# A vision-tower block on one core: the first image's patch embedding ahead of the weight setup, and hand-ordered first and last three turns

## The diff under test

The constants of the embedding (`wtok`, `btok`) get a semaphore of their own and are loaded first, then the first two tiles of the first image's patches, then all other constants. TensorE and VectorE run the first image's embedding before their setup; TensorE's wait for the finished setup moves to the first `qk` of the first image, and ScalarE and GpSimd wait for the memsets (`setup_vec` 1) instead of the whole setup. One setup product moves from a bank of the ring `front` to a score bank. The turns -2 to 0 and 31 to 33 no longer run the common body: on each of the five engines two new functions, `opening` and `closing`, list their parts in an order of their own. The instructions are otherwise the same. Shown are the loads, the setup, TensorE's two lists and the first part of VectorE's; the lists of the other engines are of the same kind.

```diff
@@ -172,15 +172,15 @@
             return ctx.enter_context(nc.semaphore(name))
 
 
-        consts = []
-
-        def const(name, dram, dt=fp32):
+        first_consts, consts = [], []
+
+        def const(name, dram, dt=fp32, first=False):
             t = sb(name, list(dram.shape), dt)
-            consts.append((t[:], dram))
+            (first_consts if first else consts).append((t[:], dram))
             return t
 
-        wtok_s = const("wtok_s", wtok)
-        btok_s = const("btok_s", btok)
+        wtok_s = const("wtok_s", wtok, first=True)
+        btok_s = const("btok_s", btok, first=True)
         bout_s = const("bout_s", bout)
         bx_s = const("bx_s", bx)
         temp_s = const("temp_s", temp)
...
@@ -372,10 +373,12 @@
 
             return slice(0, HEADS if t < NT - 1 else HEADS // 2)
 
-        def over_images(body):
-
-            for n in range(-2, BATCH + 2):
+        def over_images(opening, body, closing):
+
+            opening()
+            for n in range(1, BATCH - 1):
                 body(Turn(n))
+            closing()
 
         def two_back(img, s):
 
@@ -399,11 +402,17 @@
 
                 sp.nop(nofuse=True)
 
+            for t, dram in first_consts:
+                sp.dma_start(t, dram).then_inc(first_in, 16)
+            for t in range(2):
+                sp.dma_start(patches[t][:], xt[0][:, :, cols_of(t)]).then_inc(patches_in[t], 16)
             for t, dram in consts:
                 sp.dma_start(t, dram).then_inc(consts_in, 16)
 
             def load(G, t):
 
+                if G.index() == 0 and t < 2:
+                    return
                 prior = (G, t - 2) if t >= 2 else (G.back(1), t + 2)
                 if prior[0].exists():
                     sp.wait_ge(*front.holds("tok", *prior))
...
@@ -547,24 +621,25 @@
 
                 pe.nop(nofuse=True)
 
-            pe.wait_ge(consts_in, 16 * len(consts))
-            pe.wait_ge(setup_vec, 2)
-
-            for c in range(EC):
+            pe.wait_ge(first_in, 16 * len(first_consts))
+
+            def setup():
+                pe.wait_ge(consts_in, 16 * len(consts))
+                pe.wait_ge(setup_vec, 2)
+
+                for c in range(EC):
+                    for p in C4:
+                        last = mm(score_banks[c][:, p * P:(p + 1) * P], wxT_s[:, p, c * P:(c + 1) * P],
+                                  wslice_s, start=True, stop=True)
                 for p in C4:
-                    last = mm(score_banks[c][:, p * P:(p + 1) * P], wxT_s[:, p, c * P:(c + 1) * P],
-                              wslice_s, start=True, stop=True)
-            for p in C4:
-                last = mm(score_banks[2][:, p * P:(p + 1) * P], bxrep[:, p, :], wslice_s,
-                          start=True, stop=True)
-
-            mm(front.banks[0][:, 0:P], wqT2_s, wkT2_s, start=True, stop=True)
-            for p in C4:
-                last = mm(rest.banks[p // 2][:, (p % 2) * E:(p % 2 + 1) * E], wvT2_s, wout2_s[:, p, :],
-                          start=True, stop=True)
-            last.then_inc(setup_pe, 1)
-            pe.wait_ge(setup_vec, 3)
-            pe.wait_ge(setup_act, 1)
+                    last = mm(score_banks[2][:, p * P:(p + 1) * P], bxrep[:, p, :], wslice_s,
+                              start=True, stop=True)
+
+                mm(score_banks[3][:, 0:P], wqT2_s, wkT2_s, start=True, stop=True)
+                for p in C4:
+                    last = mm(rest.banks[p // 2][:, (p % 2) * E:(p % 2 + 1) * E], wvT2_s, wout2_s[:, p, :],
+                              start=True, stop=True)
+                last.then_inc(setup_pe, 1)
 
             def split_product(out_, lhs, rhs, first=True, last=True):
 
@@ -672,6 +747,10 @@
             def qk(turn, img, which, p):
                 h_, l_ = zT_h[img.turn()], zT_l[img.turn()]
                 base = {"q": 0, "k": INNER}[which]
+                if img.index() == 0 and p == 0:
+                    pe.wait_ge(setup_vec, 3)
+                    pe.wait_ge(setup_act, 1)
+                    take_wait()
                 bank_ = empty(front, which, p, turn)
                 cols = slice(base + p * P, base + (p + 1) * P)
                 for c in range(EC):
...
@@ -939,7 +1018,160 @@
                     tokens(turn, A, 0)
                     tokens(turn, A, 1)
 
-            over_images(body)
+            def opening():
+                a, b, c = [Turn(n) for n in (-2, -1, 0)]
+                first, second, third = [Image(n) for n in (0, 1, 2)]
+                tok(a, first, 0)
+                tok(a, first, 1)
+                tok(a, first, 2)
+                tok(a, first, 3)
+                setup()
+                norms(a, first)
+                gram(b, first, 0)
+                gram(b, first, 1)
+                qk(b, first, "q", 0)
+                tok(b, second, 0)
+                gram(b, first, 2)
+                gram(b, first, 3)
+                tok(b, second, 1)
+                qk(b, first, "k", 0)
+                tok(b, second, 2)
+                tok(b, second, 3)
+                qk(b, first, "k", 1)
+                qk(b, first, "q", 1)
+                qk(b, first, "q", 2)
+                score_step(first, 0)
+                norms(b, second)
+                score_step(first, 1)
+                score_step(first, 2)
+                score_step(first, 3)
+                gram(c, second, 0)
+                gram(c, second, 1)
+                qk(c, first, "k", 2)
+                vals(c, first, 0)
+                score_step(first, 4)
+                score_step(first, 5)
+                vals(c, first, 1)
+                vals(c, first, 2)
+                score_step(first, 6)
+                qk(c, first, "q", 3)
+                score_step(first, 7)
+                vals(c, first, 3)
+                qk(c, first, "k", 3)
+                score_step(first, 8)
+                qk(c, second, "q", 0)
+                pv(c, first, 0)
+                score_step(first, 9)
+                tok(c, third, 0)
+                gram(c, second, 2)
+                gram(c, second, 3)
+                score_step(first, 10)
+                tok(c, third, 1)
+                score_step(first, 11)
+                qk(c, second, "k", 0)
+                score_step(first, 12)
+                pv(c, first, 1)
+                tok(c, third, 2)
+                tok(c, third, 3)
+                score_step(first, 13)
+                qk(c, second, "k", 1)
+                qk(c, second, "q", 1)
+                pv(c, first, 2)
+                score_step(second, 0)
+                score_step(second, 1)
+                score_step(second, 2)
+                qk(c, second, "q", 2)
+                norms(c, third)
+
+            def closing():
+                a, b, c = [Turn(n) for n in (BATCH - 1, BATCH, BATCH + 1)]
+                before, pre, last = [Image(n) for n in (BATCH - 3, BATCH - 2, BATCH - 1)]
+                qk(a, last, "k", 2)
+                token_tr(a, before)
+                score_step(last, 3)
+                token_q(a, before)
+                score_step(last, 4)
+                token_scores(a, before)
+                pv(a, pre, 3)
+                vals(a, last, 0)
+                attn_tr(a, before)
+                vals(a, last, 1)
+                blend(a, before)
+                vals(a, last, 2)
+                mixes(a, before, 0)
+                score_step(last, 5)
+                mixes(a, before, 1)
+                score_step(last, 6)
+                qk(a, last, "q", 3)
+                outputs(a, before, 0)
+                outputs(a, before, 1)
+                outputs(a, before, 2)
+                outputs(a, before, 3)
+                score_step(last, 7)
+                proj(a, pre, 0)
+                proj(a, pre, 1)
+                proj(a, pre, 2)
+                proj(a, pre, 3)
+                vals(a, last, 3)
+                qk(a, last, "k", 3)
+                pv(a, last, 0)
+                score_step(last, 8)
+                score_step(last, 9)
+                pv(a, last, 1)
+                score_step(last, 10)
...
+                outputs(c, last, 3)
+
+            over_images(opening, body, closing)
 
 
         @block.scalar
@@ -955,7 +1187,7 @@
             A_(wqkv_h[:, :, 2 * INNER:], wv_f, ACT.Copy)
             A_(wout_h[:], wout_f, ACT.Copy)
             A_(wfx_h[:], wfx_f, ACT.Copy).then_inc(setup_act, 1)
-            act.wait_ge(setup_vec, 3)
+            act.wait_ge(setup_vec, 1)
 
             def exps(B, s):
                 for j in range(2):
...
@@ -1233,43 +1619,46 @@
             dve.wait_ge(setup_vec, 1)
             V.memset(ones_fx[0:DH, :], 1.0)
             V.memset(ones_log[DH:P, :], 1.0)
-            dve.wait_ge(consts_in, 16 * len(consts))
-            V.tensor_scalar(temp_s[:], temp_s[:], 0.1, 5.0, ALU.max, ALU.min).then_inc(setup_chain, 1)
-            V.tensor_scalar(diag_s[:], identb_s[:], DIAG, None, ALU.mult)
```

(492 more changed lines are left out.)

115 lines of the change are left out of this document (108 added, 7 removed).

## The computation

```python
h = patches(x) @ W.T + b                           # 441 x 768 @ 768 x 256, per image
# attention, on z = layernorm(h)
d2 = x2[:, :, None] + x2[:, None, :] - 2 z @ z.T   # diagonal raised to the largest float
adj = the 32 smallest of each row of d2
q, k, v = split(z @ Wqkv)                          # 8 heads of 64
out = softmax(where(adj, q @ k.T * SCALE, -inf)) @ v
h = h + out @ Wout + bout
# slice attention, on z2 = layernorm(h)
fx_mid, x_mid = z2 @ W_fx + b_fx, z2 @ W_x + b_x
w = softmax((x_mid @ W_slice + b_slice) / clip(temperature, 0.1, 5.0))   # 64 slices per head
token = (w.T @ fx_mid) / (w.sum(tokens) + 1e-5)
attn = softmax((token @ W_q) @ (token @ W_k).T * SCALE)
h = h + (w @ (attn @ (token @ W_v))) @ W_out + b_out
```

## Baseline

| what | value |
|---|---|
| time, median of 3 runs (lowest to highest) | 2747.25 us (2744.67 to 2747.64) |
| the profiled execution's own time; its span | 2746.26 us; 2744.4 us |
| TensorE matmul (PE) busy | 2566.5 us, 94% |
| VectorE (DVE) busy | 2354.4 us, 86% |
| GpSimd (POOL) busy | 2172.9 us, 79% |
| ScalarE (ACT) busy | 1915.2 us, 70% |
| mean granted clock of TensorE, as a share of full speed | 0.979 |

### One profiled run, no edit

How to read it: one execution, slowest core, us unless ns; L and a number is a source line. 1 busy time by engine, 2 the same in 40 slices (tenths; PEclk the granted TensorE clock), 3 DMA queues, 4 the chain that set the end, 5 groups by cost and what they waited for, 6 DMA issues and landing times. The chain is left out here.

```text
span 2744.4 us, 63811 instructions
## 1 busy us (share of the span) xinstructions
PE 2566.5 (94%) x19106; PEld 1559.5 (57%) x19106; DVE 2354.4 (86%) x6801; ACT 1915.2 (70%) x4325; POOL 2172.9 (79%) x2596
## 2 busy tenths in 40 slices
PE   3789999999999999999999999999999999999965
PEld 2345566656555665655566565566656556665533
DVE  3789999998999999899999989999999999998742
ACT  1477777777777777777777777777777777777642
POOL 1488888888888888888888888888888888888741
PEclk8899999999999999999999999999999999999986
DMA  3487877888787888788778877878887787887741
GB/s 117 85 148 142 142 140 143 152 145 138 142 143 142 140 152 145 138 144 141 142 140 152 146 138 142 142 140 143 152 145 139 138 144 141 144 151 125 117 82 28
DMA packets 1345816, 372.58 MB, mean 136 GB/s; under 512 B 1255200, under 2 KB 1344064, under 8 KB 1345472
## 3 DMA queue, kind: packets, MB, share of 16 engines
q1 hardware_dynamic: 1345472, 368.49, 75.2%
HBM read 56.07 MB, written 14.45 MB: 26 GB/s over the span
## 5 line engine op out<-in xcount | busy, mean ns | idle before, releaser
L1681 POOL TENSOR_TENSOR probs<-en,probs 128x441 f16<-128x441 f32 x896 | 914.4, 1043 | 124.0 <-ACT probs L976 119.5
L965 ACT ACTIVATE sm<-sm,nmx 128x441 f32<-128x441 f32 x896 | 583.9, 655 | 236.0 <-DVE nmx L1289 235.9
L1675 POOL TENSOR_SCALAR en<-sm,rec 128x441 f32<-128x441 f32 x896 | 584.1, 665 | 167.1 <-DVE rec L1296 167.1
L1289 DVE CUSTOM_DVE_ANT_0 sm<-scores,mask 128x441 f32<-128x441 f32 x896 | 515.9, 613 | 79.4 <-PE scores L603 29.2
L976 ACT ACTIVATE probs<-sm,rec 128x441 f16<-128x441 f32 x896 | 545.6, 656 | 53.3 <-DMA probsT<-probs 26.9
L646 PE MATMUL front<-wtok_s,patches 128*128 128x256 f32 x1536 | 367.8, 390 | 11.6 <-DVE bias_rows L1210 9.9
L646 PEld LDWEIGHTS front<-wtok_s,patches 128*128 128x128 f32 x1536 | 283.3, 191 | 86.1 <-issue 38.9
L1379 DVE MATCH_REPLACE8 score<-top,score 128x441 f32<-128x441 f32 x512 | 305.0, 605 | 0.0
L1377 DVE MAX8 top<-score 128x8 f32<-128x441 f32 x512 | 288.9, 607 | 1.2
L636 PE MATMUL rest<-probsT,v_h 128*64 128x441 f16 x2048 | 240.0, 355 | 13.9 <-DVE fx_l L1210 10.9
L571 PE MATMUL front<-zT,wqkv_h 128*128 128x441 f16 x512 | 181.0, 353 | 6.9 <-DVE q_l L1210 3.7
(11 more groups left out here) (238 smaller groups left out, 7095.9 us busy)
## 6 DMA issues: line engine op xcount, KB each, us to landing
patches<-xt SPq DMA_DIRECT2D x96, 384.0 KB, 4.3
probsT<-probs SPq DMA_TRANSPOSE x1024, 3.3
patches<-xt SPq DMA_DIRECT2D x64, 192.0 KB, 3.4
out<-res SPq DMA_DIRECT2D x32, 384.0 KB
swT<-sw_hl SPq DMA_TRANSPOSE x128, 3.2
out<-res SPq DMA_DIRECT2D x32, 57.0 KB
probsT<-wqkv SPq DMA_DIRECT2D x1, 1024.0 KB, 6.2
probsT<-wout SPq DMA_DIRECT2D x2, 512.0 KB, 7.9
```

Of the source, the lines that this page charges most:

```text
L965: A_(sm[n][:, 0:TOKENS], sm[n][:, 0:TOKENS], ACT.Exp, scale=-1.0, bias=nmx[:, n:n + 1], accum_out=den[:, n:n + 1]).then_inc(exp_done, 1)
L1289: V.tensor_tensor_reduce(out=sm[n][:, 0:TOKENS], in0=score_banks[n][:, 0:TOKENS], in1=mask[B.turn()][:, t, 0:TOKENS], scale=-SCALE, scalar ...
L1675: G_.tensor_scalar(en[j][:, 0:TOKENS], sm[n][:, 0:TOKENS], rec[:, n:n + 1], 1.0, ALU.mult, ALU.mult)\
L1681: G_.tensor_tensor(probs[n][:, 1, 0:TOKENS], en[j][:, 0:TOKENS], probs[n][:, 0, 0:TOKENS], ALU.subtract)\
```

## A guess before measuring

The middle of the run was taken as full, so only its two ends could move: start 24, first turns' order 12 and last turns' order 6 sum to 42 us, from 2747 to 2705 us; 2685 to 2727 in 8 of 10 cases.

## Timing with the edit

Run time went down by 0.86%.

With the change the kernel takes 2723.26 us (median of 4 runs, 2721.42 to 2724.26) against 2746.74 us before (median of 4 runs). The ratio is 0.9914, 95% interval 0.9902 to 0.9927: 23.5 us faster.

A forecast was written before the change was run, and what follows sets the result against it.

The forecast's parts named there:

- The step that took the setup out of the chain: Start: first embedding ahead of setup, which runs beside the layer norm; distances near 46.5 us instead of 70.5, 24 us saved.
- The step that gave the first turns' order 12 us: First turns: VectorE idles 18.7 us ahead of distances, 5.5 us ahead of embedding's rows; half counted as saved, 12 us.
- The step that gave the last turns' order 6 us: End: TensorE idles 8.3 and 4.7 us; better order of last probabilities against second layer norm may save 6 us.
- The part that was to stay as it was: End of the run: the last image's own chain, forecast to stay as it is.
- The way to the other side: Fixed orders suit the early start badly, stalling queues by more than 24 us: about 2755 us; slower given 0.03.

## Looking back

### Why the prediction was right in direction and range, and where its sum was wrong

**The main cause.** The gain is the early embedding of the first image. It takes the 18.6 us of setup out of the chain that every engine's first work hangs on; the first distances begin at 52.35 us instead of 70.50, and those 18 us reach image 0's second layer norm (18.26) and image 29's (17.96) unchanged. That the gain is so near the 18.6 us is chance: the moments came 22.3 us earlier (31.99 us instead of 54.31), and from the moments to the distances it took 20.4 us instead of 16.2. With the early embedding alone, all turns in the common order, the kernel took 2726.99 us against 2746.5 before in the same comparison, 19.5 of the 23.5 us.

**The step that took the setup out of the chain was right, its size wasn't.** The prediction forecast 24 us and the first distances at 46.5 us; they came at 52.35. The last two patch tiles landed when forecast (22.94 us, forecast 23). But from there to the moments it took 9.05 us, not the 6 us allowed, so the moments came at 31.99 us instead of 29: 3.0 us. The matmuls of the two tiles took 8.02 us of it, behind 8.03 us in which TensorE had no work, at a mean granted clock of 0.67; before, the same 24 matmuls took 5.64 us at 1.00 (full speed), 1.28 us behind those of the first two tiles. The other 2.9 us were lost behind the moments, where setup and layer norm were taken to run side by side for free. Before, each ran by itself:

```profile
24.45 3.43 DVE L1210 TENSOR_TENSOR wqkv_l<-probsT,wqkv_h 128x2048 f16<-128x2048 f32 x2 [3.86 <-ACT wfx_h L957]
...
36.81 1.38 DVE L1210 TENSOR_TENSOR bias_rows<-sw_hl,bias_rows 1x512 f16<-1x512 f32 x2
...
47.65 5.64 PE L646 MATMUL front<-wtok_s,patches 128*128 128x256 f32 x24 [1.28 <-DMA patches<-xt]
...
55.54 1.03 POOL L1691 TENSOR_TENSOR rstd<-ve,half_s 128x4 f32<-128x4 f32 x1
...
60.71 1.04 POOL L1719 TENSOR_TENSOR x2diag<-identf_s,x2row 128x512 f32<-128x512 f32 x1
```

Side by side they hold each other up: beside the setup's subtractions GpSimd's `rstd` took 3.16 us, and 1.03 us beside an idle VectorE; `x2diag` took 2.02 us, and 1.04 us before; and the last two subtractions of the setup (`bias_rows`), 0.68 us each before, took 4.18 us together. The setup took 18.2 us of VectorE. The forecast allowed 17 us, which was no reading of its row either: 18.6 us less the wait of 3.86 us for ScalarE is 14.7 us. With 3.4 us of the setup's subtractions moved to idle time the first distances came 2.9 us earlier and the kernel took 2719.79 us.

**The step that gave the first turns' order 12 us counted the same idle time twice.** The prediction read 18.7 us of VectorE's idle time ahead of the distances from a window that began at 70 us, and took half of it and of 5.5 us more. But 15.41 of the 18.7 us are the wait of the window's first instruction, which begins at 70.50: that wait lies ahead of the window but for its last 0.5 us, and is the very chain that the 24 us had already been taken from. The same two groups of VectorE's instructions before, from just behind that first instruction to image 0's second layer norm (71.2 to 210.4 us; count | busy, mean ns | idle before):

```profile
L1362 DVE SCALAR_TENSOR_TENSOR score<-front,x 128x441 f32<-128x441 f32 x10 | 6.0, 611 | 4.2 <-PE front L667 3.5 <-PE front L669 0.6
...
L1340 DVE TENSOR_TENSOR hX<-front,btok_s 128x256 f32<-128x256 f32 x9 | 3.8, 421 | 6.6 <-PE front L646 6.6
```

and the same stretch after (53.0 to 192.1 us):

```profile
L1751 DVE SCALAR_TENSOR_TENSOR score<-front,x 128x441 f32<-128x441 f32 x9 | 5.6, 618 | 2.0 <-PE front L742 1.6 <-PE front L744 0.4
...
L1729 DVE TENSOR_TENSOR hX<-front,btok_s 128x256 f32<-128x256 f32 x9 | 3.8, 424 | 10.1 <-PE front L721 10.1
```

Ahead of the distances only 4.2 us were there to be had, and the new order took 2.2 of them and lost 3.5 ahead of the embedding's rows. From the first distances to image 0's second layer norm, before:

```profile
70.50:210.39 139.89, 111.92 (x705) 60.76 (x705) 115.03 (x329) 82.85 (x189) 91.37 (x114) 0.95 0.63 114
```

and after (us; busy time of PE, PEld, DVE, ACT, POOL; granted clock; DMA share; GB/s):

```profile
52.35:192.13 139.78, 114.53 (x705) 62.14 (x704) 114.41 (x329) 82.86 (x189) 91.97 (x114) 0.91 0.63 115
```

The stretch took 139.9 and 139.8 us, 139.8 with the early embedding in the common order, and 139.3 with the new orders and the late embedding. And with the early embedding the kernel took 2726.99 us in the common order throughout, and 2727.19 us with only the first turns in the new order. So the order of the first turns is worth nothing here; beside the early embedding it even begins the distances 1.3 us later (52.35 against 51.04), since GpSimd's `x2diag`, whose product TensorE needs first, stands behind both halves of the layer norm there and ends beside the setup's last subtractions at 47.19 us, against 42.28 us with the common order.

**The step that gave the last turns' order 6 us was right in kind.** It is worth about 4 us: with the last three turns back in the common order the kernel took 2727.19 us against 2723.26, and the stretch from image 29's second layer norm to the end 210.2 us against 206.9. Over all six kernels that stretch took 210.2 to 211.9 us in the common order and 204.7 to 208.2 us in the new one. The part that was to stay as it was did: from the last image's transpose to the end of the span, 62.3 us before and after. Which of the moves within those turns makes the 4 us stays open.

**The way to the other side did not happen.** The strongest risk in the prediction was a fixed order that stalls the queues by more than the start gains (2755 us). The 30 common turns keep their pace: from image 0's transpose to image 29's it takes 2323.2 us before and 2323.5 after.

So the forecast of 24 + 12 + 6 = 42 us became 18 + 0 + 4 = 22 in the profiled executions (23.5 by the medians), and the time lay in the range only because its slow end stood 22 us above the forecast: the time missed the forecast by 18 us, and no term of the sum allowed for that.

### What to carry to other kernels

Idle time in a table cut from a window belongs to the instruction behind it: before it is added to a saving, look at the window's first instruction, whose wait may lie ahead of the window and be in the sum already. To see what an order is worth, compare the time between the same two events in both traces; here it stayed at 139.3 to 139.9 us, however differently the idle time was spread. A setup that moves off the chain should be placed against GpSimd's small operations too, and VectorE's idle time while the data is still on its way is the better place for it.

### What the runs showed of the hardware

VectorE and GpSimd held each other up for nearly the whole of the other's instruction, both ways. An operation of GpSimd on 128 x 4 elements took 1.03 us beside an idle VectorE. With the change it took 3.16 us, when a subtraction with both inputs in SBUF, 2.28 us long, had started 0.01 us ahead of it; with that subtraction moved away it took 2.10 us, when one of 1.22 us had started 0.02 us ahead. A cast of 128 x 1024 on VectorE that took 0.69 us before took 2.87 us with the early embedding alone, when GpSimd's addition of 2.33 us had started 0.02 us ahead of it. Two subtractions of one partition, 0.68 us each before, took 1.43 and 2.74 us with the change, beside GpSimd's 2.02 and 2.79 us, so a VectorE instruction's small size did not spare it. The Trainium skill (SBUF — State Buffer, section "SBUF: two separate sides") tells of a port pair that the two engines share as an exclusive lock, held for the whole instruction, with the loser fully blocked; these numbers agree with it.
